# Scatter-adds of experts split over two sums, added up by TensorE at the end

**Profiler page.** How to read it: one execution, slowest core, us unless ns; L and a number is a source line. 1 busy time by engine, 2 the same in 40 slices (tenths; PEclk the granted TensorE clock), 3 DMA queues, 4 the chain that set the end, 5 groups by cost and what they waited for, 6 DMA issues and landing times. The chain is left out here.

```text
span 1719.3 us, 27015 instructions
## 1 busy us (share of the span) xinstructions
PE 1458.2 (85%) x10117; PEld 985.4 (57%) x10172; DVE 1061.9 (62%) x2457; ACT 668.4 (39%) x1321; POOL 633.4 (37%) x1037
## 2 busy tenths in 40 slices
PE   5799898898899988675999999999999988686871
PEld 3555554555566654234667666766676677564661
DVE  4666767666345447684877787777777832446453
ACT  3354444443222235542554555444544522121112
POOL 3110101000000000156876687768766870102343
PEclk8899999999899999898999999999999966797996
DMA  2000000000202012413124412442243113511454
GB/s 67 1 1 1 14 26 1 26 1 14 74 13 78 25 56 92 94 43 68 33 55 87 87 38 50 87 84 42 49 87 81 29 22 74 169 50 43 102 130 136
DMA packets 222339, 95.81 MB, mean 56 GB/s; under 512 B 165849, under 2 KB 211074, under 8 KB 222210
## 3 DMA queue, kind: packets, MB, share of 16 engines
q1 hardware_dynamic: 216978, 82.02, 20.4%
q0 software_dynamic: 5232, 12.06, 2.8%
HBM read 62.37 MB, written 31.69 MB: 55 GB/s over the span
## 5 line engine op out<-in xcount | busy, mean ns | idle before, releaser
L1959 DVE SCALAR_TENSOR_TENSOR carried_x<-d_prep,k_cw,carried_x 128x511 f32<-128x511 f32 (+2 forms) x288 | 214.6, 746 | 23.8 <-ACT carried_x L1809 16.8
L1935 POOL TENSOR_TENSOR d_blk<-d_blk,k_small 64x30 f32<-64x30 f32 (+4 forms) x360 | 202.8, 563 | 28.2
L1613 PE MATMUL d_prep<-k_hT,k_w 128*128 128x512 f32 x384 | 188.8, 616 | 15.8 <-DVE carried_x L1959 5.2
L1931 POOL TENSOR_TENSOR k_small<-d_blk 64x30 f32<-64x30 f32 (+4 forms) x360 | 189.1, 525 | 27.3
L604 DVE TENSOR_REDUCE a_top<-a_turn 128x4 f32<-128x512 f32 (+3 forms) x240 | 148.6, 652 | 53.6 <-PE a_turn L243 39.7
L466 ACT ACTIVATE a_probs<-a_acc 128x896 f32<-128x896 f32 x128 | 116.1, 916 | 110.0 <-PE a_acc L282 76.6
L1644 PE MATMUL d_prep<-d_kq 128*128 128x256 f32 x384 | 101.0, 403 | 49.6 <-DVE d_AT L2002 27.4
L528 POOL TENSOR_SCALAR a_stack<-a_parts 128x64 bf16<-128x64 bf16 x128 | 29.2, 262 | 239.3 <-DVE a_parts L589 239.3
L1644 PEld LDWEIGHTS d_prep<-d_kq 128*128 128x128 f32 x384 | 67.9, 194 | 84.1 <-DVE d_AT L2002 39.5
L1809 ACT ACTIVATE carried_x<-d_prep,k_cw 128x512 f32<-128x512 f32 x96 | 65.9, 687 | 125.5 <-PE d_prep L1613 125.2
L1613 PEld LDWEIGHTS d_prep<-k_hT,k_w 128*128 128x128 f32 x384 | 68.2, 197 | 76.6 <-issue 53.1
(11 more groups left out here) (371 smaller groups left out, 3273.5 us busy)
## 6 DMA issues: line engine op xcount, KB each, us to landing
d_alpha<-mid_alpha SPq DMA_DIRECT2D x48, 256.0 KB, 4.2
carried_x<-mid_x SPq DMA_DIRECT2D x8, 512.0 KB, 3.9
mid_x<-carried_x POOLq DMA_DIRECT2D x7, 512.0 KB, 3.6
mid_gate<-p_gate SPq DMA_DIRECT2D x4, 768.0 KB, 3.4
mid_v<-k_wide SPq DMA_DIRECT2D x4, 768.0 KB, 3.6
d_v_h<-mid_v SPq DMA_DIRECT2D x12, 256.0 KB, 6.6
d_gate_h<-mid_gate SPq DMA_DIRECT2D x12, 256.0 KB, 5.5
mid_a_blk<-d_AT SPq DMA_DIRECT2D x48, 64.0 KB, 2.5
```

Of the source, the lines that this page charges most:

```text
L1613: last = nc.tensor.matmul(PB[f % 2][:], w[:, n % 2, i, k, :], hT[:, k, b * T:(b + 1) * T], start=k == 0, stop=k == CK - 1)
L1931: nc.gpsimd.tensor_tensor(pr, blk[:, 0:t, t:t + 1].broadcast_to([lanes, t, m]), blk[:, t:t + 1, t + 1:BLK].broadcast_to([lanes, t, m]), AL ...
L1935: nc.gpsimd.tensor_tensor(blk[:, 0:t, t + 1:BLK], blk[:, 0:t, t + 1:BLK], pr, ALU.subtract).then_inc(subst, 1)
L1959: ins = nc.vector.scalar_tensor_tensor(dst, PB[f % 2][:, 0:T - j], cw[:, n % 2, f % 2, TAPS - 1 - j:TAPS - j], dst, ALU.mult, ALU.add)
```

**Starting point.**

| what | us |
|---|---|
| time, median of 3 runs | 1719.52 |
| the profiled execution, its own time | 1721.18 |
| the profiled execution, its span in the trace | 1719.3 |
| first scatter-add begins | 1601.09 |
| last scatter-add begins | 1692.57 |
| its landing releases the loads of `y` | 1696.33 |
| VectorE begins with batch 0 of the final norm | 1700.15 |
| ScalarE begins with its last eight tiles | 1711.15 |

**Computes.**

```python
xg = xpad[buf]                                              # 16 x 128 rows
gact = jax.nn.silu(jnp.einsum('ech,ehi->eci', xg, w_gate))
mid = gact * jnp.einsum('ech,ehi->eci', xg, w_up)
eout = jnp.einsum('eci,eih->ech', mid, w_down) * wbuf[..., None]
y = jnp.zeros((T + 1, h), x.dtype).at[buf.reshape(-1)].add(eout.reshape(-1, h))[:T]
shared = jax.nn.silu(x @ sw_gate) * (x @ sw_up) @ sw_down
...
x = _layernorm(x + y + shared)
```

**Modification.** There is a second sum `z` in device memory, zeroed whole (17 tiles of 128 rows) by a DMA that is issued after the weight loads of expert 1. Even experts add into `y`, odd experts into `z`, and each scatter-add waits for the landing of the one before it on its own sum. At the end both sums are loaded (`z` into the place of x3), `y` as soon as the even experts have landed, `z` as soon as the odd ones have. TensorE adds them up in PSUM by products with the identity matrix, with `late` as a third part for batches 2 and 3: eight products of 128x256 each for batches 0 and 1, twelve for batches 2 and 3. VectorE's statistics and ScalarE's last step read PSUM.

```diff
+        FB = [[bank[:].rearrange("p (t c) -> p t c", t=2) for bank in pair] for pair in (GB[2:4], TB, GB[0:2])] + [[bank[:] for bank in YB]]
...
             for e in range(M_E):
                 experts(e)
-            sp.wait_ge(scattered, 16 * M_E)
+                if e == 1:
+                    sp.dma_start(d["z"].rearrange("(n p) c -> p n c", p=P), zeros[:, None, :].broadcast_to([P, TILES + 1, C])).then_inc(z_zeroed, 16)
+            sp.wait_ge(scattered[0], 16 * (M_E // 2))
             for b in range(BATCH):
                 sp.dma_start(y_in[:, b, :, :], y_b[b, :, :, :]).then_inc(f_in[b], 16)
+            sp.wait_ge(scattered[1], 16 * (M_E // 2))
+            for b in range(BATCH):
+                sp.dma_start(x3[:, b, :, :], z_b[b, :, :, :]).then_inc(z_in[b], 16)
...
+            def sum_up(b):
+                if b == 1:
+                    pe.wait_ge(xgT_ready, M_E)
+                    pe.wait_ge(row_ready, M_E // 2)
+                elif b == 2:
+                    pe.wait_ge(e_gated, M_E)
+                elif b == 3:
+                    pe.wait_ge(e_scaled, M_E)
+                pe.wait_ge(f_in[b], 16)
+                pe.wait_ge(late_ready, BATCH - EARLY)
+                pe.wait_ge(z_in[b], 16)
+                parts = [y_in[:, b, :, :], x3[:, b, :, :]] + ([late[:, b - EARLY, :, :]] if b >= EARLY else [])
+                for t in range(NT):
+                    for n, part in enumerate(parts):
+                        last = nc.tensor.matmul(FB[b][t // 2][:, t % 2, :], ident[:], part[:, t, :], start=n == 0, stop=n == len(parts) - 1)
+                last.then_inc(f_summed, 1)
...
             def shift(b):
                 act.wait_ge(f_off_ready, b + 1)
                 for t in range(NT):
-                    ins = nc.scalar.activation(final[:, b, t, :], y_in[:, b, t, :], ACT.Identity, bias=f_off[:, b, t:t + 1], scale=f_rms[:, b, t:t + 1])
+                    ins = nc.scalar.activation(final[:, b, t, :], FB[b][t // 2][:, t % 2, :], ACT.Identity, bias=f_off[:, b, t:t + 1], scale=f_rms[:, b, t:t + 1])
...
             def scatter(e):
-                if e:
-                    pool.wait_ge(scattered, 16 * e)
+                s = e % 2
+                if e == 1:
+                    pool.wait_ge(z_zeroed, 16)
+                if e >= 2:
+                    pool.wait_ge(scattered[s], 16 * (e // 2))
                 pool.wait_ge(e_scaled, e + 1)
                 pool.sem_inc(carrier_pool)
-                nc.gpsimd.indirect_dma_start(d["y"], bass.IndirectOffsetOnAxis(ap=rows[:, e, :], axis=0), out_e[:, e % 2, :], None,
-                                             compute_op=ALU.add).then_inc(scattered, 16)
+                nc.gpsimd.indirect_dma_start(d["z" if s else "y"], bass.IndirectOffsetOnAxis(ap=rows[:, e, :], axis=0), out_e[:, s, :], None,
+                                             compute_op=ALU.add).then_inc(scattered[s], 16)
...
             def scale_rows(e):
                 s = e % 2
                 dve.wait_ge(e_downed, e + 1)
                 if e >= 2:
-                    dve.wait_ge(scattered, 16 * e - 16)
+                    dve.wait_ge(scattered[s], 16 * (e // 2))
...
             def measure(b):
-                dve.wait_ge(f_in[b], 16)
-                if b >= EARLY:
-                    dve.wait_ge(late_ready, b - EARLY + 1)
-                    link(nc.vector.tensor_tensor(y_in[:, b, :, :], y_in[:, b, :, :], late[:, b - EARLY, :, :], ALU.add))
-                for t in range(NT):
-                    ins = nc.vector.bn_stats(stats[:, t, :], y_in[:, b, t, :])
+                dve.wait_ge(f_summed, b + 1)
+                for t in range(NT):
+                    ins = nc.vector.bn_stats(stats[:, t, :], FB[b][t // 2][:, t % 2, :])
```

More of the change, by code:

```diff
@@ L2211, in layer1_output @@
         late_ready = sem("late_ready")
-        (hot, looked, row_ready, g_named, scattered, xg_turned, xgT_ready, e_hidden, e_silued, e_gated,
+        (hot, looked, row_ready, g_named, xg_turned, xgT_ready, e_hidden, e_silued, e_gated,
          e_downed, e_scaled) = (sem("e_" + n) for n in (
-             "hot", "looked", "row_ready", "g_named", "scattered", "xg_turned", "xgT_ready",
+             "hot", "looked", "row_ready", "g_named", "xg_turned", "xgT_ready",
              "hidden", "silued", "gated", "downed", "scaled"))
         f_chain, f_var, f_rstd, f_off_ready, f_done, f_stored = (sem("f_" + n) for n in ("chain", "var", "rstd", "off", "done", "stored"))
-        f_in = [sem(f"f_in{b}") for b in range(BATCH)]
+        f_in, z_in = ([sem(f"f_{n}_in{b}") for b in range(BATCH)] for n in "yz")
+        z_zeroed, f_summed = sem("z_zeroed"), sem("f_summed")
         w_in = [sem(f"e_w_in{s}") for s in range(2)]
@@ L2220, in layer1_output @@
         x3_stored = sem("x3_stored")
+        scattered = [sem(f"e_scattered{s}") for s in range(2)]
         gathered = [sem(f"e_gathered{s}") for s in range(2)]
@@ L2227, in layer1_output @@
         y_b = d["y"][0:TOKENS, :].rearrange("(b t p) c -> b p t c", p=P, t=NT)
+        z_b = d["z"][0:TOKENS, :].rearrange("(b t p) c -> b p t c", p=P, t=NT)
         final_b = d["out"].rearrange("(b t p) c -> b p t c", p=P, t=NT)
@@ L2446, in _ @@
                 down_rows(e)
+            def sum_up(b):
[14 more added lines that the diff above has]
+                last.then_inc(f_summed, 1)
+            for b in range(BATCH):
+                sum_up(b)
         @block.scalar
@@ L2876, in whole_program @@
     for name, shape in (("x1", (n_tok, C)), ("x2", (n_tok, C)), ("gate", (n_tok, VDIM)), ("v", (n_tok, VDIM)), ("o", (n_tok, VDIM)),
-                        ("a_blk", blocks), ("u_blk", blocks), ("l_blk", blocks), ("x3", (n_tok + CAP, C)), ("y", (n_tok + CAP, C)),
+                        ("a_blk", blocks), ("u_blk", blocks), ("l_blk", blocks), ("x3", (n_tok + CAP, C)), ("y", (n_tok + CAP, C)), ("z", (n_tok + CAP, C)),
                         ("alpha", (D_H * TILES, P))):
```

**Outcome.** The edit cost 0.71% of the run time.

The changed kernel takes 1733.70 us (median of four runs, 1730.11 to 1736.29), the kernel before 1720.01 beside it. The ratio is 1.0071, with a 95% interval of 1.0047 to 1.0096: slower by 0.71%, clear of the runs' spread. When both kernels were run again later it was 1.0077 (1.0057 to 1.0097). The profiled execution took 1736.29 us, with a span of 1734.4 us, 15.1 over the 1719.3 of before.

The account below looks back on a forecast made before the run. Landings of late scatter-adds were taken as the bound: 4.7 us gained there, mostly repaid by loading 4 MB and TensorE's sums, ending 1709.8 to 1714.3; with 10.4 us after, 1720.2 to 1724.7, about 1 less possible. Forecast 1720.3 us, range 1716.3 to 1725.0.

Parts of the forecast that it names:

- "40 products" at "0.226 us each": TensorE's final sums: 40 identity products, each 0.226 us at full clock or 0.45 at clock 0.50.
- The clock: TensorE's final sums: clock likely 0.50 after idling, possibly staying there; batch 0 cold 3.6 us, batch 1 1.8 to 3.6.
- The early loads: Kernel end: even sum's loads start at about 1688, so the odd sum's batch 0 lands near 1699, the last near 1705.
- The gain in the loop: Expert loop's end: last scatter-add begins near 1687.8 instead of 1692.57 and lands near 1691.6, 4.7 us gained.
- earlier gathers: Late expert loop: gathers that come earlier let TensorE gain some 2 us.
- Nothing moved in the first half of the experts: Up to about 1661 us: TensorE and gathers queued behind even scatter-adds pace the experts, so no gain there.
- The last part: VectorE's last statistics to the kernel's end: 10.4 us as before, with perhaps a little saved by ScalarE.
- The idea that the end pays the loop's gain back: Whole kernel: the 4.7 us gained in the scatter-add chain and the cost of final loads and sums nearly cancel.
- the sum that gave 1720.2: Kernel end, low case: TensorE's sums end at 1709.8, then about 10.4 us to the end.

**Why the prediction was wrong.**

The prediction was 1720.3 us, no change beyond 0.2%, with a range up to 1725.0. Measured were 1733.7 us, slower by 0.71%. The main cause is TensorE's sums at the end: the 40 identity products take 19.5 us in a row, where VectorE alone had needed 8.8 us from its first statistics to its last, so they put 10.7 us on the path. With the same two sums added by VectorE instead this stretch took 13.8 us, so 5.7 of the 10.7 us are TensorE's price and the other 5.0 come with having a second sum to add at all. The second cause is that the last scatter-add landed 4.5 us later, under the loads of the other sum. From the start of the last scatter-add to the end the two make 15.1 us, with 0.1 of small differences. Against them stand 2.7 us gained in the expert loop, which makes 12.4; the rest of the measured 13.7 is within the spread of the runs.

**The step that failed: "40 products" at "0.226 us each".** The prediction took a row of another product of this shape, 24 records in 5.42 us, for 24 products. The source line behind that row makes 12: four tiles with three products each. In the trace each 32-bit product of 128x256 is two records, and it costs 0.43 us at full clock: the 40 products of the changed kernel's sums are 80 records. With TensorE's sums put into the kernel before, which keeps its one sum, eight products of a batch were sixteen records and took 3.45 us at a granted clock of 1.00, and the kernel came out slower at a ratio of 1.0026 (1.0014 to 1.0038). In the changed kernel the batches took 5.67, 3.45, 5.18 and 5.19 us, where the prediction had 3.6, 1.8 to 3.6, 2.7 to 5.4 and 2.7. The line of the source and the count in the row side by side would have shown the factor of two.

The Trainium skill, page "FP8 and Floating Point Precision", section "TensorE Precision Notes", says that a true FP32 product takes four passes through the array. The 0.43 us of this trace agree with 0.427 us, an estimate from that page's number: four passes of 256 columns, one column taken in each cycle at 2.4 GHz.

**The clock was a smaller part, and sized about right at its low end.** The prediction let the first batch run at 0.50 after TensorE's idle stretch, at a loss of 1.8 us, and left room for more. The granted clock was 0.50 from 1704.70 to 1708.00 and 0.91 in the 4 us behind; the first eight products took 5.67 us against 3.45 for the next eight, 2.2 us lost. Products at full clock throughout would still take 17.3 us by the 0.43 us of a product, an estimate; no run kept TensorE busy ahead of its sums.

**The early loads were taken for free.** The prediction started the loads of the even sum while the last scatter-add was under way and still gave that one 3.75 us. It took 8.21, and 8.09 in a second trace. With the loads held until both sums were complete it took 3.80, so it was the loads that slowed it: DMA was 0.87 busy beside it, against 0.31 before. The profile lists the loads under the hardware queue (2026 packets while the scatter-add was under way, 75.5% of the 16 DMA engines' time) and the scatter-add under the software queue (144 packets, 10.1%). Before, the same 144 packets took 30.5% of the 3.7 us. So its own packets held the engines no longer than before (0.8 us against 1.1, worked out from these shares), and the added 4.4 us went into waiting, not into moving its packets.

The Trainium skill, page "DMA: Bandwidth & Descriptors", section "Queues, rings and completion order", says that an engine takes turns between the queues that have work for it, a packet at a time. The trace agrees in so far as packets of both queues were moved in the same 8.2 us. How the turns were shared, no run here shows.

In the sum of the prediction this hardly shows, and that is luck. From the start of the last scatter-add to TensorE's first product it had 11.2 us (1687.8 to 1699), and this took 12.15: the landing came 4.4 us later than predicted, but the first batch of the odd sum was there 3.9 us after it instead of 7.4, as the even sum had been loaded meanwhile.

Holding the loads back gave only 2.8 us of the stretch from the last scatter-add to the end (39.08 against 41.85), since the first pair of loads then took 5.9 us instead of 3.9, and in the whole time this gain was lost in the spread. With VectorE's sums as well the time fell by 7.85 us on one chip, from 1741.74 to 1733.89.

**The gain in the loop was overrated.** The prediction expected 4.7 us: 2.7 us from the wait for a landing, the time by which the last scatter-add had begun after its rows were scaled, and 2 from earlier gathers. The scatter-adds no longer wait for each other, yet the stretch from the first to the last became shorter by 2.7 us only (91.48 to 88.80), and by 2.1 to 2.9 in the five traces of kernels with two sums. The wait gave 1.9 of them, since the last scatter-add still begins 0.77 us after its rows are scaled where it had been 2.67, and the work ahead of that scaling 0.8. What limits it now is the order of GpSimd's queue: the gather for a later expert goes out behind a scatter-add that waits for its own rows, lands after 4.2 us, and TensorE waits for it. That is read from the traces; no run changed the order of the queue.

**What was right.** Nothing moved in the first half of the experts: the scatter-adds of experts 0 and 8 began 56.3 us apart before and 56.2 after. The last part, from VectorE's last statistics to the end, was given 10.4 us and took 10.2. The zeroing of the second sum was left out of the sum, and with it alone in the kernel before the ratio was 0.9998 (0.9985 to 1.0011). The idea that the end pays the loop's gain back was right too, but it pays it back several times over.

With the products at their real size and the prediction's other terms unchanged, batch 0 at 6.9 us at half clock and the others at 3.5, 5.2 and 5.2 from 1699 on, the sums end at 1719.8 and the kernel at 1730.2, which is outside the range. Measured against the trace, the sum that gave 1720.2 missed the end of the span at 1734.4 by 14.2 us: 8.7 in the products (19.5 instead of 10.8), 2.0 in the loop, 0.9 from the last scatter-add to the first product, 0.2 less in the last part, and 2.7 because the first scatter-add of this execution came later, which is spread of the runs.

**What to carry to other kernels.**

Before a row's mean is used as the price of an operation, divide the row's count by the operations that its source line issues. A 32-bit product of 128x256 with the identity costs 0.43 us here, so an add of two 128x1024 tiles costs TensorE 3.45 us, eight products at full clock, and VectorE 1.24 us. Taking a wait out of a chain gains only up to the next chain behind it, and loads that are let go early, beside a small transfer that everything waits for, can lengthen just that transfer.

**What the runs showed of the hardware.**

The last scatter-add, 128 rows of 1 KB, took 3.7 to 3.8 us with no loads beside it and 7.6 to 8.2 us beside 2 MB of loads (five traces without, three with). In all three its own 144 packets took 10 to 11% of the engines' time, which is 0.8 us, and in the other five 30 to 33% of 3.7 to 3.8 us, which is 1.1 to 1.2. From the landing to the first data it took 5.9 to 6.0 us where a batch of both sums, 512 KB each, was loaded as a pair, and 3.8 to 4.2 where one batch was still wanted. ScalarE's last step was slightly shorter from PSUM than from SBUF: four tiles in 1.93 us against 2.07, and the last part took 10.2 us in the four traces that read PSUM, 10.4 to 10.5 in the four that read SBUF.
